# Row, norm and last biases summed in the dense stage, added to the rows by the second attention layer

## The chip, the cores and the metric

The kernel runs on one core of one Trainium2 chip. The metric is the device time of an execution in microseconds (us). Engines are named as in the profile: PE (TensorE matmul) and PEld (its weight load), DVE (VectorE), ACT (ScalarE), POOL (GpSimd), SP (SyncE, which here only issues transfers). A name with q behind it (SPq, ACTq) is the part of an engine that issues.

## The reference

The input is x, 10000 rows of 512, with 2500 random edges and a self loop at each node. With LN for a layer norm without weights:

```
xn  = LN(x)
h   = relu(gat(xn, W1, b1));  h = relu(gat(h, W2, b2))     # 4 heads of 256, softmax over a node's edges
gnn = h @ Wfc + bfc
mix = linear_attention(xn) @ out_w.T + out_b + xn          # 8 heads, elu + 1 features, its own norm inside
s   = x + gnn + mix
out = s + moe(LN(s))                                       # 8 experts, 2 chosen per row, a capacity limit
```

So a row of s takes, beside the products, four things known early or constant: x, xn (the residual of the mix), bfc and out_b.

## The kernel before

All is float32; products are split into a high and a low part and done as three matmuls. Rows go in 79 tiles of 128. Each engine has its own program in each stage, and semaphores set the order; the loops are unrolled by two, with `p` the buffer of the pair.

**Dense stage** (`tiles_in`). For each tile: load x; DVE takes mean and variance (L612 to L623); ACT normalises to `xn` (L552); PE turns it (L699) into a PSUM bank, `pst`, that is the same bank as `psh0`, the first bank of the product; ACT copies the turned tile as the high part (L559), DVE makes the low part (L628). PE multiplies by W1 (36 matmuls) and by the weights of keys and values (12), L707, and adds the key features of the tile before into sums (L717). ACT empties the three product banks into `h_rows` (L572). From the keys ACT makes an exponential and a relu (L577, L578), DVE the features (L639, L642), their running sum (L645), then the low parts of xn (L653) and of the features (L649). In each body DVE first does the statistics of the next tile, then the work listed; ACT first normalises the next tile and then empties the banks; PE does both products, the turn of the next tile, then L717. SP only loads x, two buffers, each freed by a normalisation.

**Attention layers** (`gat_items`, twice). Some 82 items, tiles of nodes with up to 64 edges each. POOL gathers edge rows (L995), DVE and ACT form the softmax (L1143 to L1171, L1050 to L1053), PE gathers weighted rows (L1241), DVE combines (L1181), PE turns the result (L1249), ACT applies bias and relu (L1064) and the high part (L1071), DVE and POOL the low parts (L1136, L1008), and PE multiplies (L1255). In the second layer the product has one bank of 512 columns per item, in turn `psh0` and `psh1`, which ACT copies out at the end of its body (L1102); SP stores it to `gnn_out` (L981). SP also loads the state of the item three ahead (L959) and waits in its program order for each.

**Tail** (`tail_groups`). 20 groups of four tiles, in rounds that overlap three stages of three groups: queries of group r, the mix of group r-1, the experts of group r-2. Here x is loaded again; ACT scales and shifts it (`rows`, L1656: x times 1 plus its scale plus its shift, from the saved statistics, which is x plus xn times the saved root), POOL adds the rows of `gnn_out` (L1603) and the biases (L1605) into `g_x_sum`, and DVE adds this to the mix product in PSUM (`summed`, L1757) with statistics behind it (L1759, L1761). DVE's program for a round is: queries' division and features (L1730, L1737), the choice of experts (`choose`, L1829 to L1857) between the second and third feature, gates (L1864 to L1876), norms (L1741, L1745, L1750), `summed`, results (L1767). PE's L1917 (`measure`) needs the four features of the group.

Of the kernel before, what the change touches and what calls it, by code (L numbers as in the profile page):

```python
# [106 lines left out]
def build(nc, x, src, dst, W1, as1, ad1, b1, W2, as2, ad2, b2, Wfc, bfc, qkv_w, qkv_b, out_w, out_b,  # L107
# [5 lines left out]
    xtt = nc.dram_tensor("x_norm_t_parts", (NPAD, 2 * D), f32)  # L113
    slots = nc.dram_tensor("slot_table", (NITEMS * SLOTS, 1), i32)
    keep = ExitStack()
    with keep:
# [17 lines left out]
        dram = dict(h1t=h1t, h2t=h2t, yt=yt, slots=slots, xtt=xtt)  # L134
        with ExitStack() as st:
            wq = st.enter_context(nc.sbuf_tensor("wq", [P, 2, KD, D], f32r))
            with ExitStack() as first:
                sem = semaphores(nc, first)
                pre = dict(w1=first.enter_context(nc.sbuf_tensor("w1_stage", [P, KD, ROW], f32)),
                           qkv=first.enter_context(nc.sbuf_tensor("qkv_stage", [P, 12, D], f32)),  # L140
                           att=first.enter_context(nc.sbuf_tensor("att_rep", [P, 2, HC], f32)),
                           loaded=sem("weights_loaded"), src=dict(w1=W1, qkv=qkv_w, att=(as1, ad1)))
                edges(nc, K, pre, src, dst, dram)
                dense_in(nc, K, pre, wq, x, qkv_b, gamma, beta, dram)
            gat(nc, K, 1, b1, W2, as2, ad2, dram["h1t"], dram["h2t"], dram)
            gat(nc, K, 2, b2, Wfc, None, None, dram["h2t"], dram["yt"], dram)
            tail(nc, K, wq, x, bfc, out_w, out_b, Wr, br, fW1, fb1, fW2, fb2, out, dram)
# [204 lines left out]
def dense_in(nc, K, pre, wq, x, qkv_b, gamma, beta, dram):  # L352


    with ExitStack() as st:
        def sb(name, shape, dt=f32):
            return st.enter_context(nc.sbuf_tensor(name, shape, dt))

        w1 = sb("w1", [P, 2, KD, ROW], f32r)
        wkv = sb("wkv", [P, 2, KD, 2 * D], f32r)  # L360
        bkv = sb("bkv", [P, 2 * D])
        with ExitStack() as prep:
            weights_in(nc, K, pre, prep, w1, wkv, bkv, wq, qkv_b, gamma, beta)
        tiles_in(nc, K, st, w1, wkv, bkv, x, dram)
# [103 lines left out]
def tiles_in(nc, K, st, w1, wkv, bkv, x, dram):  # L468
    def sb(name, shape, dt=f32):
# [18 lines left out]
    one = sb("one_column", [P, 1])  # L488
    gt = sb("x_by_k", [P, KD, D])
# [20 lines left out]
    def _(e):  # L510
        with e.Fori(0, TRIPS) as t:
            it = e.snap(t)
            for p in range(2):
                i = it * 2 + p
                e.wait_ge(S["xn_ready"], i + 1)
                e.dma_start(xb[:, p, :], x[bass.ds(i * P, P), :]).then_inc(x_in[p], 16)
        e.wait_ge(S["xn_ready"], NT)
        e.dma_start(xb[0:LAST, 0, :], x[(NT - 1) * P:N, :]).then_inc(x_in[0], 16)
        e.wait_ge(x_in[0], 16 * (TRIPS + 1))

# [86 lines left out]
    def _(e):  # L607
# [22 lines left out]
        def body(i, it, p, ahead=True):  # L630
# [35 lines left out]
        low(0, 0)  # L666
        low_rows(0, 0)
# [88 lines left out]
A_STEPS = 14  # L756
A_START = 9


def gat(nc, K, layer, bias, W, att_s, att_d, table, result, dram):  # L760
# [4 lines left out]
    with ExitStack() as st:  # L765
# [4 lines left out]
        gat_items(nc, K, st, layer, w, bcol, table, result)  # L770
# [116 lines left out]
def gat_items(nc, K, st, layer, w, bcol, table, result):  # L887
# [43 lines left out]
    ho = sb("next_rows", [P, 2, OW])  # L931
    psb, psp, psa0, psa1, pst, psh0, psh1, psh2 = (ps(n) for n in ("ps_b", "ps_p", "ps_a0", "ps_a1", "ps_t", "ps_h0", "ps_h1", "ps_h2"))
# [19 lines left out]
    def _(e):  # L952

        for p in range(2):
            e.sem_inc(h_out[p], 16)
# [4 lines left out]

        load(0, 0)
        load(1, 1)
        e.wait_ge(S["combined"], 2)
        load(2, 0)
        n = pairs(e)
        with e.Fori(0, n) as tt:
            it = e.snap(tt)
            for p in range(2):
# [11 lines left out]
                wait_apart(e, h_out[1 - p], it * 16 + (16, 32)[p], S["ended"])  # L980
                e.dma_start(res[bass.ds(t * P, P), :], ho[:, p, :]).then_inc(h_out[p], 16)  # L981
        for p in range(2):
            wait_apart(e, h_out[p], n * 16 + 16, S["ended"])
# [54 lines left out]
    def _(e):  # L1038
# [3 lines left out]
        e.sem_inc(S["h0_taken"], 1 if first else 2)  # L1042
# [37 lines left out]
        with e.Fori(0, n) as tt:  # L1080
            it = e.snap(tt)
            for p in range(2):
# [16 lines left out]
                else:  # L1099
                    e.wait_ge(S["h0_done"], i + 3)  # L1100
                    e.wait_ge(h_out[p], it * 16 + 16)
                    e.activation(ho[:, p, :], (psh0, psh1)[p][:, :], ACT.Copy).then_inc(S["h0_taken"], 1)  # L1102

    @block.vector
    def _(e):
# [89 lines left out]
        with e.Fori(0, n) as tt:  # L1195
            it = e.snap(tt)
            c.base, c.n = e.snap(it * start + (start + before)), 0
            for p in range(2):
# [3 lines left out]
                first_low(i, p)  # L1202
                softmax_exponents(i + 2, it + 1, p, base[1])
# [6 lines left out]
            assert c.n == start, (c.n, start)  # L1210

# [95 lines left out]
def tail(nc, K, wq, x, bfc, out_w, out_b, Wr, br, fW1, fb1, fW2, fb2, out, dram):  # L1307

    with ExitStack() as st:
        def sb(name, shape, dt=f32):  # L1310
# [4 lines left out]
                 b2=sb("expert_b2", [GROWS, D], f32r), ks=sb("ksum_by_head", [P, KD, 32]), bias=sb("bias_rep", [P, D]),  # L1315
                 br=sb("router_b_rep", [P, GT, NE]), b1=sb("expert_b1_c", [P, 2]), sel=sb("expert_rows", [GROWS, 2 * P], f32r),
                 head=sb("head_rows", [P, D], f32r), part=sb("low_rows", [P, 1]),
                 xs=sb("x_scale", [P, NG * GT]), xc=sb("x_shift", [P, NG * GT]),
                 tri=sb("earlier_b", [P, P], bf16), one=sb("ones_bf", [P, P], bf16), i8=sb("iota_8", [P, NE]))
        with ExitStack() as prep:  # L1320
            tail_weights(nc, K, prep, T, bfc, out_w, out_b, Wr, br, fW1, fb1, fW2, fb2)
        tail_groups(nc, K, st, T, wq, x, out, dram)


def tail_weights(nc, K, st, T, bfc, out_w, out_b, Wr, br, fW1, fb1, fW2, fb2):
# [9 lines left out]
    ob = sb("out_b_rep", [P, D])  # L1335
# [27 lines left out]
    def _(e):  # L1363
        e.dma_start(T["bias"][:, :], bfc.rearrange("(o c) -> o c", o=1).to_broadcast([P, D])).then_inc(act_in, 16)
        e.dma_start(ob[:, :], out_b.rearrange("(o c) -> o c", o=1).to_broadcast([P, D])).then_inc(act_in, 16)
# [8 lines left out]
        e.wait_ge(act_in, 64)  # L1374
# [53 lines left out]
    def _(e):  # L1428
# [17 lines left out]
        e.wait_ge(act_in, 64)  # L1446
# [9 lines left out]
        c.mark(e.tensor_tensor(T["bias"][:, :], T["bias"][:, :], ob[:, :], ALU.add))  # L1456
# [8 lines left out]
def tail_groups(nc, K, st, T, wq, x, out, dram):  # L1465
# [8 lines left out]
    xb, yb, xn3, ob = (sb(n, [P, GT, D]) for n in ("g_x_sum", "g_y", "g_zn", "g_out"))  # L1474
# [26 lines left out]
    names = ("q_done q_ready qrelu_ready dve_apart chain_b chain_r sum_a sum_b sum_ready m_done m_taken rs_ready "  # L1501
# [4 lines left out]
    x_in, x_in2, y_in, t_in, stored = (sem("t_" + n) for n in ("x_in", "x_in2", "y_in", "turned_in", "stored"))  # L1506
# [41 lines left out]
    def _(e):  # L1548
        HALF = REST - 1

# [12 lines left out]
        def load(r):  # L1563
# [4 lines left out]
            e.wait_ge(S["sum_ready"], r * GT + 2 * GT)  # L1568
            e.dma_start(yb[:, 0:REST if last else GT, :], tiles(y, r, 0, REST if last else GT)).then_inc(y_in, 16)
            e.wait_ge(S["z_ready"], r * GT + 2 * GT)  # L1570
            e.dma_start(xb[:, 0:HALF, :], tiles(x, r, 0, HALF)).then_inc(x_in, 16)
            if last:
                e.dma_start(xb[0:LAST, HALF, :], x[(NT - 1) * P:N, :]).then_inc(x_in2, 16)
            else:
                e.dma_start(xb[:, HALF:GT, :], tiles(x, r, HALF, GT)).then_inc(x_in2, 16)
# [6 lines left out]
        for s in (x_in, x_in2, y_in):  # L1582
            e.wait_ge(s, 16 * NG)
# [3 lines left out]
    def _(e):  # L1587
        apart = S["pool_apart_t"]
        e.sem_inc(S["sum_ready"], 2 * GT)
# [38 lines left out]
    def _(e):  # L1628
# [23 lines left out]
        def rows(u, js):  # L1652
            wait_apart(e, x_in, u * 16 + 16, S["act_apart_t"])
            wait_apart(e, x_in2, u * 16 + 16, S["act_apart_t"])
            for j in js:
                e.activation(xb[:, j, :], xb[:, j, :], ACT.Identity, bias=T["xc"][:, bass.ds(u * GT + j, 1)],  # L1656
                             scale=T["xs"][:, bass.ds(u * GT + j, 1)]).then_inc(S["sum_a"], 1)

        def body(r, p, on):
# [11 lines left out]
            if b:  # L1671
                rows(u, (0, 1))
# [6 lines left out]
            if b:  # L1679
                rows(u, (2, 3))  # L1680
# [28 lines left out]
    def _(e):  # L1709
# [353 lines left out]
```

## Time and profile before

| | us |
|---|---|
| median of 3 runs (4142.32 to 4151.56) | 4150.14 |
| the profiled execution, its own time | 4146.5 |
| its span in the trace | 4144.9 |

| engine | busy us | share |
|---|---|---|
| PE | 3755.7 | 91% |
| PEld | 3151.0 | 76% |
| DVE | 2543.4 | 61% |
| ACT | 2116.1 | 51% |
| POOL | 1192.6 | 29% |

| transfer on SP | KB | us to land (median) |
|---|---|---|
| dense stage: x rows | 256 | 2.6 |
| second layer: store to `gnn_out` | 256 | 2.0 |
| layers: state rows | 520 | 3.6 |
| tail: x rows, two per group | 512 | 3.8 |
| tail: rows of `gnn_out` | 1024 | 7.6 |

The dense stage runs from about 152 to 1106 us, the first attention layer from 1168, the second ends at 3132, and the tail's groups run from 3165 to the end. In the lines below a row is: start, length, engine, line, operation, what it writes and reads, count, and in square brackets how long the engine was idle before it and who ended that. Matmul rows are pipelined, so lengths of a run of matmuls overlap with the next row. In the list of groups, the number after the bar is the busy time of the group in us and then the mean of one in ns.

### The profile page before, as it was taken

What the parts mean: (1) busy time and instruction counts of PE and PEld (TensorE: products, weight loads), DVE (VectorE), ACT (ScalarE), POOL (GpSimd) and SP (SyncE); (2) the same over time, 40 slices, a digit from 0 to 9 for tenths busy, and PEclk for the clock granted to TensorE, in tenths of its full rate; (3) what the DMA queues carried; (4) which work ended last, traced back from release to release, by engine and by line L of the source; (5) the groups of instructions that cost most, each with busy time, mean ns of one, the idle gap of its engine ahead of it and who ended that gap; (6) DMA issues with size and microseconds to landing.
All of it is one profiled execution on the core that took longest, in us unless ns stands there. A gap on an engine that the chain in (4) does not pass through costs nothing. (4 is left out here: it accounts for less than half of the span.)

```text
span 4144.9 us, 76792 instructions
## 1 busy us (share of the span) xinstructions
PE 3755.7 (91%) x20508; PEld 3151.0 (76%) x20508; DVE 2543.4 (61%) x7400; ACT 2116.1 (51%) x5215; POOL 1192.6 (29%) x1524
## 2 busy tenths in 40 slices
PE   2799999999659999999999688888995999999997
PEld 1599999999659999999999566666664677777775
DVE  9654444454565555555555477777774676777675
ACT  0466666666434444444444466666663444444442
POOL 0333330000132222222222233333332444444442
PEclk9999999999879999999999799999998999999998
DMA  1133333323212222222222222222223333333321
GB/s 63 57 114 112 109 113 115 114 112 115 100 57 85 86 88 80 88 86 86 88 82 86 88 97 96 94 97 96 92 97 110 122 111 111 116 116 111 111 101 39
DMA packets 224349, 398.12 MB, mean 96 GB/s; under 512 B 32794, under 2 KB 114842, under 8 KB 224314
## 3 DMA queue, kind: packets, MB, share of 16 engines
q1 hardware_dynamic: 177306, 271.66, 19.2%
q10 hardware_dynamic: 25184, 84.56, 5.2%
q0 software_dynamic: 21824, 41.50, 3.4%
q8 instruction: 14, 0.23, 0.0%
q14 instruction: 21, 0.17, 0.0%
HBM read 253.23 MB, written 167.66 MB: 102 GB/s over the span
## 5 line engine op out<-in xcount | busy, mean ns | idle before, releaser
L1255 PE MATMUL ps_h<-w_next,features_t_parts 128*128 128x346 f32 (+2 forms) x7680 | 1518.9, 347 | 74.1 <-DVE features_t_parts L1136 74.1
L1255 PEld LDWEIGHTS ps_h<-w_next,features_t_parts 128*128 128x128 f32 x7680 | 1246.7, 189 | 200.3 <-issue 91.4
L1064 ACT ACTIVATE features_t<-ps_t,bias_c 128x128 f32<-128x128 f32 x1296 | 370.7, 369 | 338.6 <-PE ps_t L1249 331.8
L1008 POOL TENSOR_TENSOR features_t_parts<-features_t,features_t_parts 128x512 fp32r<-128x512 f32 x160 | 206.0, 1288 | 1015.4 <-ACT features_t_parts L1071 1015.4
L707 PE MATMUL ps_h<-w,x_norm_t 128*128 128x346 f32 x2844 | 466.6, 321 | 1.6 <-DVE x_norm_t L628 1.6
L707 PEld LDWEIGHTS ps_h<-w,x_norm_t 128*128 128x128 f32 x2844 | 458.2, 189 | 8.4 <-issue 1.9
L1050 ACT ACTIVATE weights_steep<-ps_b,exponent_shifts 128x64 f32<-128x64 f32 x656 | 215.2, 328 | 407.9 <-DVE exponents L1156 407.9
L1181 DVE SCALAR_TENSOR_TENSOR state<-state,base_scale,ps_a 128x256 f32<-128x256 f32 x648 | 267.8, 476 | 44.2 <-PE ps_a L1241 43.7
L1143 DVE TENSOR_REDUCE edge_max<-ps_b 128x4 f32<-128x256 f32 x164 | 69.2, 422 | 326.4 <-PE ps_b L1225 326.4
L1899 PE MATMUL ps_rot<-g_xn_t,wq 128*128 128x512 f32 x960 | 248.6, 410 | 12.3 <-DMA g_xn_t<-x_norm_t_parts 12.3
L628 DVE TENSOR_TENSOR x_norm_t<-ps_h,x_norm_t 128x512 fp32r<-128x512 f32 x79 | 54.7, 692 | 308.0 <-ACT x_norm_t L559 308.0
L717 PE MATMUL ps_g<-k_feat_parts,x_norm_parts 128*128 128x512 f32 x960 | 240.8, 399 | 1.4 <-DVE k_feat_parts L649 1.4
L1932 PE MATMUL ps_rot<-mix_out_w,g_q_parts 128*128 128x512 f32 x960 | 237.1, 399 | 0.0
L707 PE MATMUL ps_k<-wkv,x_norm_t 128*128 128x512 f32 x948 | 233.4, 395 | 0.0
L1899 PEld LDWEIGHTS ps_rot<-g_xn_t,wq 128*128 128x128 f32 x960 | 182.4, 195 | 56.7 <-issue 14.2
L995 POOL DMA_INDIRECT edge_rows<-h_table,edge_index x166 | 180.3, 1086 | 145.2 <-POOL edge_index L991 144.6
L1051 ACT ACTIVATE weights_flat<-ps_b,exponent_shifts 128x64 f32<-128x64 f32 x656 | 218.2, 333 | 0.0
L1932 PEld LDWEIGHTS ps_rot<-mix_out_w,g_q_parts 128*128 128x128 f32 x960 | 177.8, 188 | 40.9 <-issue 0.8
L1071 ACT ACTIVATE features_t_parts<-features_t 128x512 fp32r<-128x512 f32 x322 | 205.8, 639 | 5.1
L1249 PE MATMUL ps_t<-ident,state 128*128 128x128 f32 x1296 | 200.5, 277 | 6.4 <-DVE state L1181 3.7
L707 PEld LDWEIGHTS ps_k<-wkv,x_norm_t 128*128 128x128 f32 x948 | 176.3, 188 | 34.4
L717 PEld LDWEIGHTS ps_g<-k_feat_parts,x_norm_parts 128*128 128x128 f32 x960 | 174.4, 188 | 36.2 <-DVE k_feat_parts L649 1.9
(354 smaller groups left out, 6338.7 us busy)
## 6 DMA issues: line engine op xcount, KB each, us to landing
state<-h_table SPq DMA_DIRECT2D x166, 520.0 KB, 3.6
h_table<-next_rows SPq DMA_DIRECT2D x80, 520.0 KB, 2.7
h_table<-h_rows ACTq DMA_DIRECT2D x79, 520.0 KB, 2.7
g_xn_t<-x_norm_t_parts SPq DMA_DIRECT2D x80, 512.0 KB, 5.9
x_norm_t_parts<-x_norm_t ACTq DMA_DIRECT2D x79, 512.0 KB, 3.5
gnn_out<-next_rows SPq DMA_DIRECT2D x80, 256.0 KB, 2.0
x_rows<-in_x_dram SPq DMA_DIRECT2D x78, 256.0 KB, 2.6
g_x_sum<-in_x_dram SPq DMA_DIRECT2D x39, 512.0 KB, 3.8
```

The source lines that it names most:

```text
L707: last = e.matmul(o, xt[:, p, a, k * P:(k + 1) * P], w[:, b, k, c0:c1], start=(k == 0 and n == 0), stop=(k == KD - 1 and n == 2))
L717: last = e.matmul(psg[k][:, :], xp[0:rows, p, a, k * P:(k + 1) * P], kp[0:rows, b, :], start=False, stop=(final and m == 2))
L1008: e.tensor_tensor(ft[:, p, 1, D:HC], ff[:, 1, :], ft[:, p, 0, D:HC].bitcast(f32), ALU.subtract).then_inc(S["second_ready"], 1)
L1050: e.activation(steep[:, h, :], psb[:, cols], ACT.Exp, bias=shift[:, h:h + 1])
L1051: last = e.activation(flat_e[:, h, :], psb[:, cols], ACT.Exp, bias=shift[:, HEADS + h:HEADS + h + 1], scale=0.2)
L1064: last = e.activation(ff[:, j, b * P:(b + 1) * P], pst[:, b * P:(b + 1) * P], ACT.Relu, bias=bcol[:, 4 * j + b:4 * j + b + 1])
L1071: e.activation(ft[:, p, 0, j * D:(j + 1) * D], ff[:, j, :], ACT.Copy).then_inc(S[("first_hi", "second_hi")[j]], 1)
L1181: last = e.scalar_tensor_tensor(state[:, 2 + p, head_at(h):head_at(h) + C], flat[:, bass.ds(o + head_at(h), C)], cs[:, h:h + 1], a, ALU.mu ...
L1249: last = e.transpose(pst[:, b * P:(b + 1) * P], state[:, 2 + p, chunk_at(k):chunk_at(k) + P], K["ident"][:, :])
L1255: last = e.matmul(out, ft[:, p, a, k * P:(k + 1) * P], w[:, b, k, c0:c1], start=(k == 0 and n == 0), stop=(k == KH - 1 and n == 2))
L1899: last = e.matmul(bank("q", j)[:, :], wq[:, w, k, j * P:(j + 1) * P], xt[:, m, k, :], start=(k == 0 and n == 0), stop=(k == KD - 1 and n = ...
L1932: last = e.matmul(bank("o", j)[:, :], qp[:, m, k, j * P:(j + 1) * P], T["mw"][:, w, k, :], start=(k == 0 and n == 0), stop=(k == KD - 1 an ...
```

## The change

The dense stage computes s without its products: DVE forms x + xn times the saved root, adds bfc + out_b (summed once at the start), and SP stores the 512 columns in a new table `x_sums`. The second layer loads these rows, and DVE adds them to the product as it leaves PSUM, in place of ACT's copy; the add of an item stands in DVE's body of the next item. The tail loads neither x nor the two biases, has no scaling on ACT and no adds on POOL, and `summed` reads the rows of `gnn_out` as loaded. The core of the diff:

```diff
 # dense stage, SP: two loads ahead, then load of tile i+2 and store of the sum of tile i
+                e.wait_ge(S["sum_ready"], i + 1)
+                e.dma_start(xb[:, p, :], x[bass.ds((i + 2) * P, P), :]).then_inc(x_in[p], 16)
+                keep_sum(i, p)
 # dense stage, DVE body
             e.tensor_tensor(ksum[0:rows, :], ksum[0:rows, :], kf[0:rows, :], ALU.add).then_inc(S["k_summed"], 1)
             if ahead:
+                sums(i + 1, it if p == 0 else it + 1, 1 - p)
                 low_rows(i + 1, 1 - p)
+        def sums(i, it, p):
+            e.wait_ge(s_out[p], it * 16 + 16)
+            e.wait_ge(S["xp_hi"], i + 1)
+            c.link(e.scalar_tensor_tensor(sx[:, p, :], xn[:, :], sq[:, 1:2], xb[:, p, :], ALU.mult, ALU.add))
+            e.tensor_tensor(sx[:, p, :], sx[:, p, :], bias[:, 0, :], ALU.add).then_inc(S["sum_ready"], 1)
 # second layer, SP: behind the store of item i
+                if not first:
+                    load_sums(i + 2, p)
 # second layer, ACT
-                    e.wait_ge(S["h0_done"], i + 3)
-                    e.wait_ge(h_out[p], it * 16 + 16)
-                    e.activation(ho[:, p, :], (psh0, psh1)[p][:, :], ACT.Copy).then_inc(S["h0_taken"], 1)
 # second layer, DVE body
+        def summed(i, it, p):
+            e.wait_ge(S["h0_done"], i + 2)
+            e.wait_ge(h_out[p], it * 16 + 16)
+            e.wait_ge(sums_in[p], it * 16 + 16)
+            e.tensor_tensor(ho[:, p, :], (psh0, psh1)[p][:, :], sx[:, p, :], ALU.add).then_inc(S["h0_taken"], 1)
                 first_low(i, p)
+                if not first:
+                    summed(i, it, 1 - p)
                 softmax_exponents(i + 2, it + 1, p, base[1])
 # tail, SP
-            e.wait_ge(S["sum_ready"], r * GT + 2 * GT)
+            e.wait_ge(S["z_ready"], r * GT + 2 * GT)
             e.dma_start(yb[:, 0:REST if last else GT, :], tiles(y, r, 0, REST if last else GT)).then_inc(y_in, 16)
-            e.dma_start(xb[:, 0:HALF, :], tiles(x, r, 0, HALF)).then_inc(x_in, 16)
 # tail, POOL (four times per group) and ACT (four times per group)
-                    e.tensor_tensor(xb[:, j, :], xb[:, j, :], yb[:, j, :], ALU.add).then_inc(S["sum_b"], 1)
-                    e.tensor_tensor(xb[:, j, :], xb[:, j, :], T["bias"][:, :], ALU.add).then_inc(S["sum_ready"], 1)
-                e.activation(xb[:, j, :], xb[:, j, :], ACT.Identity, bias=T["xc"][:, bass.ds(u * GT + j, 1)],
-                             scale=T["xs"][:, bass.ds(u * GT + j, 1)]).then_inc(S["sum_a"], 1)
 # tail, DVE
-            e.tensor_tensor(z[:, p, j, :], bank("o", j)[:, :], xb[:, j, :], ALU.add).then_inc(S["z_ready"], 1)
+            e.tensor_tensor(z[:, p, j, :], bank("o", j)[:, :], yb[:, j, :], ALU.add).then_inc(S["z_ready"], 1)
```

Before the loop the dense stage's DVE adds the two biases (loaded by SP) and forms the first sum; the tail's preparation on DVE loses three small operations on the statistics and the add of the biases.

## Rows read from the trace of the kernel before

**Rows 1.** Stage windows: stretch, length, engines' busy us (instructions), granted clock, DMA share, GB/s.

```profile
700.00:1000.00 300.00, 300.00 (x1642) 272.24 (x1641) 149.55 (x409) 199.42 (x307) 0.00 (x0) 1.00 0.30 113
2500.00:2700.00 200.00, 179.95 (x920) 131.77 (x919) 151.85 (x543) 126.09 (x438) 70.08 (x105) 1.00 0.30 97
3500.00:3800.00 300.00, 290.14 (x1336) 215.33 (x1335) 211.13 (x493) 136.19 (x209) 132.33 (x110) 0.98 0.32 112
```

**Rows 2.** Timeline of the dense stage, one tile and the end of another.

```profile
653.46 0.60 ACT L559 ACTIVATE x_norm_t<-ps_h 128x512 fp32r<-128x512 f32 x1 [1.07 <-PE ps_h L699]
...
662.88 1.41 ACT L572 ACTIVATE h_rows<-ps_h,stat 128x346 f32<-128x346 f32 x3
...
664.56 0.60 PE L699 MATMUL ps_h<-ident,x_norm 128*128 128x128 f32 x4
...
665.19 0.60 ACT L559 ACTIVATE x_norm_t<-ps_h 128x512 fp32r<-128x512 f32 x1 [0.90 <-PE ps_h L699]
...
668.27 0.69 DVE L642 SCALAR_TENSOR_TENSOR k_feat<-k_exp,ps_k 128x512 f32<-128x512 f32 x1 [1.15 <-ACT ps_k L578]
...
669.00 0.69 DVE L645 TENSOR_TENSOR k_feat_sums<-k_feat_sums,k_feat 128x512 f32<-128x512 f32 x1
...
669.61 0.68 DVE L653 TENSOR_TENSOR x_norm_parts<-x_norm,x_norm_parts 128x512 fp32r<-128x512 f32 x1
...
671.65 0.18 DVE L614 BATCH_NORM_AGGREGATE mean_var<-bn 128x2 f32<-128x6 f32 x1 [0.15 <-DVE bn L612]
...
674.41 1.41 ACT L572 ACTIVATE h_rows<-ps_h,stat 128x346 f32<-128x346 f32 x3
...
676.27 0.60 PE L699 MATMUL ps_h<-ident,x_norm 128*128 128x128 f32 x4
```

**Rows 3.** Timeline of the weights' end and the dense stage's first tile.

```profile
137.66 2.74 DVE L460 SCALAR_TENSOR_TENSOR wq<-qkv_t,gamma_c,wq 128x512 fp32r<-128x512 f32 x4
...
158.60 0.81 ACT L552 ACTIVATE x_norm<-x_rows,stat 128x512 f32<-128x512 f32 x1 [0.54 <-DVE stat L623]
...
159.47 1.12 PE L699 MATMUL ps_h<-ident,x_norm 128*128 128x128 f32 x4 [1.76 <-ACT x_norm L552]
...
170.02 1.43 ACT L572 ACTIVATE h_rows<-ps_h,stat 128x346 f32<-128x346 f32 x3 [3.32 <-PE ps_h L707]
```

**Rows 4.** Groups by line in the tail, 3250 to 4060 us, 18 rounds.

```profile
L1851 DVE TENSOR_TENSOR r_first<-iota,r_index_f 128x32 f32<-128x32 f32 x18 | 22.9, 1275 | 0.6
L1848 DVE CAST r_index_f<-r_index 128x32 f32<-128x32 uint32 x18 | 21.3, 1181 | 0.6
...
L1837 DVE TENSOR_TENSOR r_probs<-r_exp,r_small 128x32 f32<-128x32 f32 x17 | 17.5, 1032 | 0.6
...
L1854 DVE TENSOR_TENSOR r_first<-r_first,r_second 128x32 f32<-128x32 f32 x18 | 3.4, 191 | 0.6
...
L1917 PE MATMUL ps_counts<-g_q,ksum_by_head 128*32 128x512 f32 x144 | 40.9, 605 | 0.0
```

**Rows 5.** Timeline of the tail, the first round and one of the steady ones.

```profile
3188.29 1.06 PE L1917 MATMUL ps_counts<-g_q,ksum_by_head 128*32 128x512 f32 x6
...
3482.95 1.30 POOL L1605 TENSOR_TENSOR g_x_sum<-g_x_sum,bias_rep 128x512 f32<-128x512 f32 x1
...
3485.22 2.54 PE L1917 MATMUL ps_counts<-g_q,ksum_by_head 128*32 128x512 f32 x8
...
3485.37 1.29 DVE L1737 SCALAR_TENSOR_TENSOR g_q<-g_q_exp,ps_rot 128x512 f32<-128x512 f32 x2
```

**Rows 6.** Timeline of the second attention layer.

```profile
3035.26 0.17 DVE L1127 CAST edge_logit_high<-edge_rows 128x4 fp32r<-128x4 f32 x1 [0.29 <-DMA edge_rows<-h_table,edge_index]
...
3038.18 1.28 POOL L1008 TENSOR_TENSOR features_t_parts<-features_t,features_t_parts 128x512 fp32r<-128x512 f32 x1 [3.74 <-ACT features_t_parts L1071]
...
3038.55 0.95 DVE L1146 COPY state<-state 128x4 f32 x1
```

**Rows 7.** Waits, 2300 to 3100 us: total us, times, longest us.

```profile
DVE edge_logit_high L1127 <- DMA edge_rows<-h_table,edge_index: 50.6, 76, 5.3
```

More of the change, by code:

```diff
@@ L488, in tiles_in @@
     one = sb("one_column", [P, 1])
+    sx = sb("x_sum", [P, 2, D])
+    bias = sb("last_biases", [P, 2, D])
     gt = sb("x_by_k", [P, KD, D])
@@ L510, in _, with keep_sum @@
     def _(e):
-        with e.Fori(0, TRIPS) as t:
+        def keep_sum(i, p):
+            e.dma_start(dram["xst"].ap()[bass.ds(i * P, P), :], sx[:, p, :]).then_inc(s_out[p], 16)
+        for p in range(2):
+            e.dma_start(xb[:, p, :], x[p * P:(p + 1) * P, :]).then_inc(x_in[p], 16)
+        for j, b in enumerate((bfc, out_b)):
+            e.dma_start(bias[:, j, :], b.rearrange("(o c) -> o c", o=1).to_broadcast([P, D])).then_inc(bias_in, 16)
+        with e.Fori(0, TRIPS - 1) as t:
             it = e.snap(t)
@@ L666, in _ @@
         low(0, 0)
+        for p in range(2):
+            e.sem_inc(s_out[p], 16)
+        e.wait_ge(bias_in, 32)
+        c.link(e.tensor_tensor(bias[:, 0, :], bias[:, 0, :], bias[:, 1, :], ALU.add))
+        sums(0, 0, 0)
         low_rows(0, 0)
@@ L769, in gat @@
             gat_weights(nc, K, prep, layer, w, bcol, bias, W, att_s, att_d, dram)
-        gat_items(nc, K, st, layer, w, bcol, table, result)
+        gat_items(nc, K, st, layer, w, bcol, table, result, dram["xst"])
 def gat_weights(nc, K, st, layer, w, bcol, bias, W, att_s, att_d, dram):
@@ L884, in _, with gat_items @@
             last.then_inc(turned, 1)
-def gat_items(nc, K, st, layer, w, bcol, table, result):
+def gat_items(nc, K, st, layer, w, bcol, table, result, sums):
     def sb(name, shape, dt=f32):
@@ L931, in gat_items @@
     ho = sb("next_rows", [P, 2, OW])
+    if not first:
+        sx = sb("x_sum_rows", [P, 2, D])
+        sums_in = [sem(f"sums_in{p}_") for p in range(2)]
     psb, psp, psa0, psa1, pst, psh0, psh1, psh2 = (ps(n) for n in ("ps_b", "ps_p", "ps_a0", "ps_a1", "ps_t", "ps_h0", "ps_h1", "ps_h2"))
@@ L954, in _ @@
         for p in range(2):
-            e.sem_inc(h_out[p], 16)
+            e.sem_inc(h_out[p], 16 if first or p == 0 else 32)
+        if not first:
+            e.sem_inc(sums_in[1], 16)
         def load(i, p):
@@ L959, in load, with load_sums @@
             e.dma_start(state[:, p, :], tab[bass.ds(t * P, P), :]).then_inc(loaded[p], 16)
+        def load_sums(i, p):
+            t = tile_of(e, i)
+            e.dma_start(sx[:, p, :], sums.ap()[bass.ds(t * P, P), :]).then_inc(sums_in[p], 16)
         load(0, 0)
         load(1, 1)
+        if not first:
+            load_sums(0, 0)
         e.wait_ge(S["combined"], 2)
         load(2, 0)
+        if not first:
+            e.wait_ge(S["h0_taken"], 2)
+            load_sums(1, 1)
         n = pairs(e)
@@ L978, in _ @@
                 e.sem_inc(S["ended"], 1)
-                wait_apart(e, h_out[1 - p], it * 16 + (16, 32)[p], S["ended"])
+                if first or p:
+                    wait_apart(e, h_out[1 - p], it * 16 + (16, 32)[p], S["ended"])
+                else:
+                    wait_apart(e, h_out[1], it * 16 + 32, S["ended"])
                 e.dma_start(res[bass.ds(t * P, P), :], ho[:, p, :]).then_inc(h_out[p], 16)
+                if not first:
+                    load_sums(i + 2, p)
         for p in range(2):
-            wait_apart(e, h_out[p], n * 16 + 16, S["ended"])
+            wait_apart(e, h_out[p], n * 16 + (16 if first or p == 0 else 32), S["ended"])
+            if not first:
+                wait_apart(e, sums_in[p], n * 16 + (16, 32)[p], S["ended"])
             wait_apart(e, loaded[p], n * 16 + (32, 16)[p], S["ended"])
@@ L1041, in _ @@
         e.sem_inc(S["f_ready"], 1)
-        e.sem_inc(S["h0_taken"], 1 if first else 2)
+        e.sem_inc(S["h0_taken"], 1)
         e.sem_inc(S["h1_taken"], 1)
@@ L1120, in _ @@
         e.tensor_scalar(absent[:, :, :], twin[:, :].unsqueeze(1).to_broadcast([P, HEADS, SLOTS]), NEG, None, ALU.mult).then_inc(S["neg_ready"], 1)
+        if not first:
+            c.link(e.memset(sx[:, 1, :], 0.0))
+            c.link(e.memset(psh1[:, :], 0.0))
         before = c.n
+        def summed(i, it, p):
[3 more added lines that the diff above has]
+            e.tensor_tensor(ho[:, p, :], (psh0, psh1)[p][:, :], sx[:, p, :], ALU.add).then_inc(S["h0_taken"], 1)
         def prepare(i, it, p):
@@ L1202, in _ @@
                 first_low(i, p)
+                if not first:
+                    summed(i, it, 1 - p)
                 softmax_exponents(i + 2, it + 1, p, base[1])
@@ L1210, in _ @@
             assert c.n == start, (c.n, start)
+        if not first:
+            summed(e.snap(n * 2), n, 1)
     @block.tensor
@@ L1304, with tail @@
 GROWS = 96
-def tail(nc, K, wq, x, bfc, out_w, out_b, Wr, br, fW1, fb1, fW2, fb2, out, dram):
+def tail(nc, K, wq, out_w, Wr, br, fW1, fb1, fW2, fb2, out, dram):
     with ExitStack() as st:
@@ L1462, in _, with tail_groups @@
         e.wait_ge(p_taken, KD)
-def tail_groups(nc, K, st, T, wq, x, out, dram):
+def tail_groups(nc, K, st, T, wq, out, dram):
     def sb(name, shape, dt=f32):
@@ L1473, in tail_groups @@
     GN = GT * P
-    xb, yb, xn3, ob = (sb(n, [P, GT, D]) for n in ("g_x_sum", "g_y", "g_zn", "g_out"))
+    yb, xn3, ob = (sb(n, [P, GT, D]) for n in ("g_y", "g_zn", "g_out"))
     z = sb("g_z", [P, 2, GT, D])
@@ L1581, in _ @@
         load(FULL)
-        for s in (x_in, x_in2, y_in):
-            e.wait_ge(s, 16 * NG)
+        e.wait_ge(y_in, 16 * NG)
         e.wait_ge(t_in, 16 * GT * NG)
@@ L1670, in body @@
                 query(r, 0)
-            if b:
-                rows(u, (0, 1))
             if a:
```

76 lines of the change are left out of this document (29 added, 47 removed).

## The prediction

> **What bounds the kernel now.** I read the stage windows first, then one period of each stage on the timeline, then the groups by line. The windows [rows 1] give three regimes. In the dense stage (700 to 1000 us) TensorE (PE) is busy 300.00 of 300 us and VectorE (DVE) 149.55: PE sets the pace, a tile costs one PE period. In the second attention layer (2500 to 2700) PE is busy 179.95 of 200 and waits in every item. In the tail (3500 to 3800) PE is busy 290.14 of 300, with waits on DVE. The granted clock is 0.98 to 1.00 in all three.
>
> The half-busy DVE of the dense stage misleads. One tile follows a ring [rows 2]: PE turns x (L699, 664.56), ScalarE (ACT) takes it (L559, 665.19), DVE its low part, ACT the exponentials, DVE L642 (668.27), L645 (669.00), L653 (669.61), L649, then the statistics of the next tile, ACT normalises (L552), ACT empties ps_h (three L572, end 674.41 + 1.41 = 675.82), and only then may PE turn the next tile, because that goes into the bank ps_h0. L572 stands behind L552 on ACT, so it inherits DVE's lateness. PE turns again at 676.27: the period is 11.71 us. From L559's start (665.19) to L572's end (675.82) is 10.63; the turn takes 0.63 up to L559 (664.56 to 665.19); and where PE did wait for ACT, it began 0.06 after ACT's end (L552 ends at 158.60 + 0.81 = 159.41, L699 starts at 159.47 [rows 3]). The ring is thus 10.63 + 0.63 + 0.06 = 11.32 long: slack 0.39. In the tile before, L559 at 653.46 and L572's end at 662.88 + 1.41 = 664.29 give 10.83, ring 11.52, slack 0.19 [rows 2]. The two alternate; the mean slack is 0.29 us.
>
> **Dense stage.** `sums` puts two DVE operations between L645 and L653, inside this ring. The first (scalar_tensor_tensor, both tensors in SBUF) is priced by the four L460, 2.74/4 = 0.69 [rows 3]; the second, linked to it, is an add like L653, 0.69. In the stream an operation starts 0.61 after an independent one (L645 to L653) and 0.73 after one it depends on (L642 to L645) [rows 2], so the two add 0.73 + 0.61 = 1.34 us. The waits of `sums` are old by then: the store of two tiles back, and the x_norm copy that `low_rows` waits for anyway. Queued behind them are L653, L649, the statistics, then L552, L572 and PE. With 0.29 of cover the period becomes 11.71 + 1.34 - 0.29 = 12.76, or 1.05 per tile. There are 79 tiles, 78 turn-to-turn steps, and the first is not bound this way: ACT there idles 3.32 before L572 [rows 3] against 1.34 + 0.73 for the one add of the biases and the first sum. So 77 x 1.05 = **81 us later**. Bounds: slack 0.39 everywhere 77 x 0.95 = 73, slack 0.19 77 x 1.15 = 89; with 0.10 more in the link, such as stands before L614 (0.15 idle [rows 2], where L645 follows L642 after 0.04), 97.
>
> On SP the load of x for tile i+2 now waits for the sum of tile i instead of the norm of tile i. It has more than a period until its statistics, where such a load lands in 2.6 us (the transfers in the table ahead); the 79 stores of 256 KB, 2.0 us each like those of the second layer, stand behind it and are waited for two tiles later. I cost them at nothing: the period covers both.
>
> A rule of the Trainium skill (TensorE: Matmul & The Clock Gate, HAM oscillation) says idle gaps of PE can bring the lower clock back. The second layer already has PE idle 20 of 200 us in pieces every item and holds 1.00 [rows 1]; that is why this rival gets little below.
>
> **Second layer.** ACT loses one copy per item and DVE gains one add out of PSUM, about 0.69 like the evacuations, placed between L1136 and the edge maxima. In this place DVE is being held up now: L1146 writes 128x4 and takes 0.95 us, ending at 3039.50 just as GpSimd's (POOL) L1008 ends (3038.18 + 1.28 = 3039.46) [rows 6]. The new add, with one operand in PSUM, falls into that held time: L1146 would be reached 0.6 later, at about 3039.15, and still end near 3039.5. What is left over meets DVE's wait for the gathered edge rows, 50.6 us in 76 items [rows 7], 0.67 each. I take 0. Bounds: 5 gained, a tenth of that wait, should the freed ACT let L1008 start and end sooner; lost, if only a short wait such as the 0.29 before L1127 [rows 6] covers it in every second item, 39 x (0.69 - 0.29) = 16. The whole 0.69 in all 79 items (55) is a rival below. SP stores an item about 1 us later than now, then loads sums for two items on; the state load behind these two issues waits for `combined`, which DVE reaches only after the add, so it is not passed by anything. DMA is 0.30 busy [rows 1], and the loads of sums replace those of x in the tail one for one.
>
> **Tail.** Per group go four ACT scalings, eight POOL adds of 1.30 us and two x loads; the load of y waits for `z_ready` instead, half a round later, and is needed some 30 us after. ACT and POOL do not set the round. The adds do hold up DVE: r_first (L1851, 1275 ns), the cast L1848 (1181) and r_probs (L1837, 1032) against 191 for L1854, of the same size with POOL quiet [rows 4]; on the timeline L1605 runs from 3482.95 to 3484.25 [rows 5], and L1851, begun inside it, ends with it. The excess is 1.08 + 0.99 + 0.84 = 2.91 us per group, and it goes with the adds.
>
> What is it worth? DVE reaches the last two L1737 only at 3485.37, so PE's L1917, begun at 3485.22, stretches to 2.54 [rows 5]; its mean is 40.9/18 = 2.27 per group [rows 4]. Three quarters of it, unhindered, took 1.06 (3188.29 [rows 5]); the quarters overlap, so I take 1.06 for all. 2.91 us earlier, the two L1737 end at 3485.37 + 1.29 - 2.91 = 3483.75, ahead of PE. Gain 1.21 x 18 = 22 us, and 0.7, as L653, for the bias add that stood in DVE's program before the first group: **22.5 us earlier**. Bounds: quarters that do not overlap fully, 1.41, give 15; and a few us where PE waits for the choice in the last groups, 27. Next late is what is late now: DVE's reciprocal and results before L1924. That stretch has none of the eight adds in it and stays. The Trainium skill (SBUF — State Buffer, Who interferes with whom) adds who is set free: a VectorE instruction with two SBUF inputs and a GpSimd instruction that reads SBUF exclude each other, one with a PSUM input is not held. By that rule the second layer's new add is not held by L1008 either, and the two sums of the dense stage cost their bare 1.34; no run so far shows either.
>
> **The sum**, against the profiled execution's own 4146.5 us: 4146.5 + 81 - 22.5 + 0 = **4205 us**, 1.4% slower. The median of the runs shown, 4150.14, is 3.6 above that execution, well inside the range; I do not shift for it.
>
> **Rivals.**
> *The sum hides in DVE's idle time* (not slower). DVE is free half the stage [rows 1]. If the ring had 1.34 of slack the dense stage would cost nothing: 4146.5 - 22.5 = 4124. It decides at a slack of 1.04, where 77 x (1.34 - 1.04) = 23 is what the tail returns. For it: PE has no idle time now, so nothing shows the ring's length directly. Against: each link of rows 2 starts where the last ended, and the idle piece stands before the low part, waiting for the turn itself.
> *The second layer's add is not absorbed*: 79 x 0.69 = 55 more, 4260. For it: DVE sits on the way from gathered rows to PE. Against: rows 6 and 7.
> *The tail returns nothing*, since the wait moves to another late step: 4228. For it: DVE is the later engine at the round's end anyway. Against: L1917 stands in PE's own row, with no cover.
> *The clock falls in the dense stage*: a tile's PE work of 11.7 at half speed is 11 us more, 77 x 11 = 850, about 5000. Against: rows 1.
>
> **Chances.** Forecast 0.74, hidden 0.06, not absorbed 0.10, nothing back 0.09, clock 0.01. The forecast's own ends are 4146.5 + 73 - 27 - 5 = 4187 and 4146.5 + 97 - 15 + 16 = 4244; the third rival lies inside. I give 4183 to 4244 as the range. A change within 0.2% (8 us) is what a measurement of this kernel can hardly tell from none: it needs the slack to lie near 1.0, 0.03. Faster is the hidden case, 0.06; slower the rest, 0.91.
>
> **What would show it.** Dense: PE's period 12.8 us, PE idle about 1 us before each L699 with ACT's L572 as its releaser; if it stays 11.7, the first step is wrong. Tail: L1851, L1848 and L1837 near 190 ns, L1917 near 1.1 per group, the round 1.2 shorter. Second layer: about 9.6 per item as now, L1146 short again behind the new add.

## The result and the profile after

The changed kernel takes 4222.48 us (median of 4 runs, 4216.87 to 4226.06) against 4148.46 for the kernel before beside it: a ratio of 1.0179, 95% interval 1.0161 to 1.0197. It is slower, as forecast, by 74 us in the medians where 58.5 were forecast. Its profiled execution took 4225.48, 79 more than that of before (4146.5). What each stage contributes is read from these two executions. The three stages share the loss out otherwise than forecast, so they are read first.

Stage windows of the changed kernel, columns as in [rows 1]:

```profile
700.00:1000.00 300.00, 276.14 (x1483) 244.28 (x1481) 164.80 (x418) 180.19 (x281) 0.00 (x0) 1.00 0.34 122
...
2600.00:2800.00 200.00, 178.30 (x906) 130.46 (x905) 148.27 (x556) 112.70 (x409) 71.49 (x103) 0.99 0.38 121
3600.00:3900.00 300.00, 291.47 (x1400) 218.97 (x1402) 200.27 (x527) 125.17 (x194) 72.12 (x63) 1.00 0.31 95
```

In the dense stage PE now idles 24 of 300 us, where it idled not at all, and its clock stays at 1.00; in the tail the clock has risen from 0.98 to 1.00.

**Dense stage.** The timeline of one tile, which answers [rows 2]: L731 is the turn (L699 before), L592 the emptying of ps_h (L572), L675 and L676 the two new operations.

```profile
638.87 0.63 PE L731 MATMUL ps_h<-ident,x_norm 128*128 128x128 f32 x4 [1.11 <-ACT h_rows L592]
639.53 0.60 ACT L579 ACTIVATE x_norm_t<-ps_h 128x512 fp32r<-128x512 f32 x1 [0.81 <-PE ps_h L731]
...
643.33 0.69 DVE L665 TENSOR_TENSOR k_feat_sums<-k_feat_sums,k_feat 128x512 f32<-128x512 f32 x1
643.94 0.75 DVE L675 SCALAR_TENSOR_TENSOR x_sum<-x_norm,norm_roots,x_rows 128x512 f32<-128x512 f32 x1
644.72 0.69 DVE L676 TENSOR_TENSOR x_sum<-x_sum,last_biases 128x512 f32<-128x512 f32 x1
645.33 0.68 DVE L680 TENSOR_TENSOR x_norm_parts<-x_norm,x_norm_parts 128x512 fp32r<-128x512 f32 x1
...
650.14 1.40 ACT L592 ACTIVATE h_rows<-ps_h,stat 128x346 f32<-128x346 f32 x3
651.69 0.63 PE L731 MATMUL ps_h<-ident,x_norm 128*128 128x128 f32 x4 [0.93 <-ACT h_rows L592]
```

From turn to turn it takes 12.82 (638.87 to 651.69), for the tile after it 13.01: 12.92 in the mean, 1.21 more than 11.71. PE waits about 1 us ahead of every turn, and the releaser is L592. First turn to last it is 160.9 to 1168.7 us, before 159.5 to 1075.0: **92.3 us more**.

**Second layer.** Its first low part on DVE (L1136, now L1196) starts at 2451.8 and its last at 3237.8, before at 2355.9 and 3122.0: **19.9 us more**, where none were forecast. The same instruction over the layer, first in the kernel before, then in the changed one (ns min/median/max, first and last start):

```profile
L1136 DVE TENSOR_TENSOR features_t_parts<-features_t,features_t_parts x80: 691/693/695, 2355.9 to 3122.0; 128x512 fp32r<-128x512 f32 x80
```

```profile
L1196 DVE TENSOR_TENSOR features_t_parts<-features_t,features_t_parts x80: 691/692/1783, 2451.8 to 3237.8; 128x512 fp32r<-128x512 f32 x80
```

The median is the same; the maximum is not. Seven of the 80 take 1.68 to 1.78 us. This is one of them on the changed kernel's timeline (L1062 is POOL's low part of the second half, L1008 before), with an ordinary item ahead of it:

```profile
2483.37 0.69 DVE L1196 TENSOR_TENSOR features_t_parts<-features_t,features_t_parts 128x512 fp32r<-128x512 f32 x1 [0.45 <-issue]
...
2483.98 0.68 DVE L1181 TENSOR_TENSOR next_rows<-ps_h,x_sum_rows 128x512 f32<-128x512 f32 x1
2484.12 1.22 PEld L1319 LDWEIGHTS ps_h<-w_next,features_t_parts 128*128 128x128 f32 x6 [0.84 <-DVE features_t_parts L1196]
2484.12 1.66 PE L1319 MATMUL ps_h<-w_next,features_t_parts 128*128 128x512 f32 x6 [0.64 <-DVE features_t_parts L1196]
2484.37 1.29 POOL L1062 TENSOR_TENSOR features_t_parts<-features_t,features_t_parts 128x512 fp32r<-128x512 f32 x1 [3.21 <-ACT features_t_parts L1125]
...
2493.61 1.26 POOL L1062 TENSOR_TENSOR features_t_parts<-features_t,features_t_parts 128x512 fp32r<-128x512 f32 x1 [3.23 <-ACT features_t_parts L1125]
2493.71 1.71 DVE L1196 TENSOR_TENSOR features_t_parts<-features_t,features_t_parts 128x512 fp32r<-128x512 f32 x1 [1.10 <-issue]
2495.34 0.68 DVE L1181 TENSOR_TENSOR next_rows<-ps_h,x_sum_rows 128x512 f32<-128x512 f32 x1
...
2495.55 2.92 PE L1319 MATMUL ps_h<-w_next,features_t_parts 128*128 128x512 f32 x6 [2.38 <-DVE features_t_parts L1196]
```

In the ordinary item DVE starts first. In the other POOL starts 0.10 us first, DVE's operation takes 1 us longer and ends 0.55 after POOL's, and PE waits 2.38 us for it. Its six matmuls then take 2.92 instead of 1.66: the granted clock has fallen, as the windows around them show (before the wait, at it, and after):

```profile
2485.00:2493.00 8.00, 7.71 (x42) 5.57 (x40) 5.70 (x24) 5.11 (x20) 2.74 (x5) 1.00 0.46 151
2494.00:2498.00 4.00, 2.45 (x6) 1.82 (x6) 3.41 (x12) 0.31 (x2) 0.87 (x1) 0.61 0.17 66
2498.00:2506.00 8.00, 8.00 (x36) 5.71 (x35) 4.28 (x15) 3.59 (x16) 2.07 (x4) 0.77 0.37 108
```

**Tail.** From the first spread (L1924, now L1953) to the last it takes 3311.1 to 4144.1, before 3196.9 to 4066.1: **36.2 us less**, where 22.5 were forecast. The groups over 18 rounds, which answer [rows 4]:

```profile
L1946 PE MATMUL ps_counts<-g_q,ksum_by_head 128*32 128x512 f32 x144 | 19.2, 605 | 0.0
L1880 DVE TENSOR_TENSOR r_first<-iota,r_index_f 128x32 f32<-128x32 f32 x18 | 3.5, 192 | 0.6
L1866 DVE TENSOR_TENSOR r_probs<-r_exp,r_small 128x32 f32<-128x32 f32 x18 | 3.4, 191 | 0.6
...
L1877 DVE CAST r_index_f<-r_index 128x32 f32<-128x32 uint32 x18 | 3.3, 181 | 0.6
```

All three DVE operations are at their bare length, and L1946 takes 19.2/18 = 1.07 per group instead of 2.27. PE's other wait in a round, for DVE's results (`g_out`) ahead of the spread, is shorter too; it alternates between 1.33 and 1.04 in the kernel before and between 1.09 and 0.88 in the changed one. One such wait of each:

```profile
3554.24 2.39 PE L1924 MATMUL ps_rot<-g_norm_parts,head_rows 128*128 128x512 f32 x4 [1.33 <-DVE g_out L1767]
```

```profile
3566.98 2.09 PE L1953 MATMUL ps_rot<-g_norm_parts,head_rows 128*128 128x512 f32 x4 [1.09 <-DVE g_out L1796]
```

### The profile page after: what moved, and what is told of

It reads as the page before. It is cut to its first block and busy times, and to the rows that moved or that the text cites. A ratio compares the mean times of both kernels' runs of the same rounds, so it can differ in the third digit from the quotient of the medians.

```text
span 4223.9 us, 77210 instructions
## 1 busy us (share of the span) xinstructions
PE 3751.0 (89%) x20508; PEld 3138.8 (74%) x20508; DVE 2586.6 (61%) x7638; ACT 2019.6 (48%) x5055; POOL 1005.4 (24%) x1364
## 5 line engine op out<-in xcount | busy, mean ns | idle before, releaser
L1062 POOL TENSOR_TENSOR features_t_parts<-features_t,features_t_parts 128x512 fp32r<-128x512 f32 x160 | 215.1, 1344 | 979.2 <-ACT features_t_parts L1125 979.2
L648 DVE TENSOR_TENSOR x_norm_t<-ps_h,x_norm_t 128x512 fp32r<-128x512 f32 x79 | 54.6, 691 | 291.1 <-ACT x_norm_t L579 291.1
```

Source lines behind the costliest of these rows:

```text
L1062: e.tensor_tensor(ft[:, p, 1, D:HC], ff[:, 1, :], ft[:, p, 0, D:HC].bitcast(f32), ALU.subtract).then_inc(S["second_ready"], 1)
```

## The experiments

**The dense sums moved.** 

> The changed kernel, with one thing moved: the two VectorE operations of a tile's sum stand one step later, where VectorE waits 3.7 us per tile for the turned rows (x_norm gets a second buffer, the root comes from the saved statistics). Theory (the sums cost because they stand in the ring, 1.21 us per tile): the tile goes back to 11.7 us, 77 x 1.21 = 93 less, about 4130 us, 18 under the kernel before. Rival (VectorE's time, the added stores or the later load of x cost, wherever the sums stand): about 4222, as the changed kernel. In between, about 4160, if only the part after the ring's slack is freed.

```diff
             e.tensor_copy(ho[:, p, DEN:ROW], ...).then_inc(S["den_ready"], 1)
+            sums(i, it, p)
             if ahead:
                 low(i + 1, 1 - p)
...
             if ahead:
-                sums(i + 1, it if p == 0 else it + 1, 1 - p)
                 low_rows(i + 1, 1 - p)
```

Measured 4126.55 us, ratio to before 0.9946 [0.9929, 0.9962]: 96 under the changed kernel. The window over the same stretch of its dense stage:

```profile
700.00:1000.00 300.00, 300.00 (x1641) 272.28 (x1640) 185.76 (x461) 199.33 (x307) 3.95 (x6) 1.00 0.37 136
```

And its timeline, with the two sums in their new place (L648 is the low part behind them):

```profile
661.60 0.17 DVE L654 COPY h_rows<-den 128x4 f32 x1
661.84 0.75 DVE L675 SCALAR_TENSOR_TENSOR x_sum<-x_norm,stat,x_rows 128x512 f32<-128x512 f32 x1
...
662.62 0.69 DVE L676 TENSOR_TENSOR x_sum<-x_sum,last_biases 128x512 f32<-128x512 f32 x1
...
665.58 0.69 DVE L648 TENSOR_TENSOR x_norm_t<-ps_h,x_norm_t 128x512 fp32r<-128x512 f32 x1 [2.26 <-ACT x_norm_t L579]
```

PE is busy 300 of 300 again, though DVE does 36 us more in this stretch than in [rows 1] and the stores and loads are those of the changed kernel. From the first turn to the last it takes 915 us, as before the change. Even behind the sums DVE idles 2.26. So it is the place that costs, not DVE's time or the transfers.

**One of the two operations.** 

> The changed kernel without the add of the last biases to each tile's sum (left out of the computation); the first of the two operations stays in the ring. Theory (ring with about 0.19 of slack; in the trace the two operations put 1.38 between L665 and L680 where 0.61 stood, and without the second and its link 0.61 of these remain): a tile costs 0.61 - 0.19 = 0.42 over 11.71, so 0.77 x 77 = 59 less, about 4163. Rival (both operations share the cost evenly): 46 less, 4176. Rival (stores and loads cost, not VectorE): 4222.

```diff
-            c.link(e.scalar_tensor_tensor(sx[:, p, :], xn[:, :], sq[:, 1:2], xb[:, p, :], ALU.mult, ALU.add))
-            e.tensor_tensor(sx[:, p, :], sx[:, p, :], bias[:, 0, :], ALU.add).then_inc(S["sum_ready"], 1)
+            e.scalar_tensor_tensor(sx[:, p, :], xn[:, :], sq[:, 1:2], xb[:, p, :], ALU.mult, ALU.add).then_inc(S["sum_ready"], 1)
```

Measured 4163.61 us, 1.0035 [1.0022, 1.0047]. Two turns on its timeline:

```profile
649.32 0.63 PE L730 MATMUL ps_h<-ident,x_norm 128*128 128x128 f32 x4 [0.23 <-ACT h_rows L592]
661.61 0.63 PE L730 MATMUL ps_h<-ident,x_norm 128*128 128x128 f32 x4 [0.39 <-ACT h_rows L592]
```

PE waits 0.23 and 0.39 where it waited about 1. The period here is 12.29, the next one 12.10; without the first step the mean is 12.20, against 11.72 in the kernel before and 12.92 in the changed one. The operation that is left puts 1.27 between L665 and the low part where 0.61 stood: 0.66 more, of which 0.48 shows in the period and 0.18 was covered. The two together put in 1.39, of which 1.20 shows and 0.19 was covered. Beyond this slack, what is put into the ring is paid in full on every tile.

**POOL's low part behind DVE's.** 

> The changed kernel, with one wait added in the second layer: GpSimd's low part of the second half (L1062) starts only when VectorE's low part of the first half (L1196) has ended. Theory (7 items in which GpSimd starts first and holds VectorE for 1.0 us, after which PE's clock falls, make the whole 20 us of the second layer): no L1196 over 0.7 us, the layer 18 to 20 shorter, about 4203. Rival (the add itself stands on the path, 0.25 per item): no change, about 4222, or later, since GpSimd starts up to 0.7 later in every item.

```diff
             wait_apart(e, S["second_hi"], i + 1, S["pool_apart"])
+            if not first:
+                wait_apart(e, S["first_ready"], i + 2, S["pool_apart"])
```

Measured 4209.77 us, 1.0150 [1.0133, 1.0167]: 13 under the changed kernel. The low part on DVE over the second layer of this kernel:

```profile
L1198 DVE TENSOR_TENSOR features_t_parts<-features_t,features_t_parts x80: 691/693/695, 2449.5 to 3220.8; 128x512 fp32r<-128x512 f32 x80
```

No low part is held, and the layer takes 771.3 us from its first to its last, 14.7 less. The expectation of 18 to 20 was too high: 5 us over the 766.1 of before are left.

**ScalarE kept busy.** 

> The changed kernel, with ScalarE in the second layer kept as busy as before: in the place of the removed evacuation it copies a constant to an unused buffer, 128x512. Theory (the removed copy lets ScalarE and so GpSimd come about 0.55 us earlier against VectorE, and that makes the two low parts meet): GpSimd starts 0.8 to 1.7 us after L1196 again, no L1196 over 0.7 us, the layer 13 to 18 shorter, 4204 to 4210. Rival (the new add delays VectorE against GpSimd): the lead stays at 0.3 and 1.1, about 4222.

```diff
+                else:
+                    e.wait_ge(S["h0_done"], i + 3)
+                    e.activation(unused[:, :].rearrange("p (a b) -> p a b", a=4), K["ident"][:, :].unsqueeze(1).to_broadcast([P, 4, P]), ACT.Copy)
```

Measured 4211.78 us, 1.0153 [1.0137, 1.0168]. On the timeline, one ordinary item of the changed kernel, then one of this kernel (its lines are L1200 and L1063):

```profile
2656.17 0.69 DVE L1196 TENSOR_TENSOR features_t_parts<-features_t,features_t_parts 128x512 fp32r<-128x512 f32 x1 [1.09 <-issue]
2656.55 1.46 POOL L1062 TENSOR_TENSOR features_t_parts<-features_t,features_t_parts 128x512 fp32r<-128x512 f32 x1 [3.24 <-ACT features_t_parts L1125]
```

```profile
2650.39 0.69 DVE L1200 TENSOR_TENSOR features_t_parts<-features_t,features_t_parts 128x512 fp32r<-128x512 f32 x1 [1.10 <-issue]
2651.21 1.29 POOL L1063 TENSOR_TENSOR features_t_parts<-features_t,features_t_parts 128x512 fp32r<-128x512 f32 x1 [3.70 <-ACT features_t_parts L1126]
```

POOL follows DVE by 0.82 instead of 0.38, no low part is held, and the layer takes 774.9 us, 11 less, a little short of the 13 to 18 expected. Work that computes nothing made the kernel 11 us faster: the copy taken from ACT is what let POOL overtake. The new add is in both kernels, so it is not enough to cause the meetings; no run removes the copy without putting in the add.

**Tail, without the adds on POOL.** 

> The kernel before, without the eight GpSimd adds of a group in the tail (y and the last biases are left out of the sum; the four ScalarE scalings and the loads stay). Theory (GpSimd's adds hold VectorE, VectorE is late at L1737, PE's L1917 stretches from 1.06 to 2.27 and now and then the clock falls behind the later wait for g_out): L1917 at 1.07, the round 1.2 shorter, 22 us less, and 10 more if the six falls of the clock go too: about 4117 to 4127. Rival (ScalarE's scalings delay the query's pieces and so L1737): L1917 stays at 2.27, about 4148.

```diff
-                    e.tensor_tensor(xb[:, j, :], xb[:, j, :], yb[:, j, :], ALU.add).then_inc(S["sum_b"], 1)
-                    e.wait_ge(S["sum_b"], u * GT + j + 1)
-                    e.tensor_tensor(xb[:, j, :], xb[:, j, :], T["bias"][:, :], ALU.add).then_inc(S["sum_ready"], 1)
+                    e.sem_inc(S["sum_b"], 1)
+                    e.sem_inc(S["sum_ready"], 1)
```

Measured 4117.47 us, 0.9931 [0.9915, 0.9948]. The time is that of the theory. Its groups are shown beside those of the next kernel.

**Tail, without the scalings on ACT.** 

> The kernel before, without the four ScalarE scalings of a group in the tail (scale and shift of the x rows are left out; GpSimd's eight adds and the loads stay). Theory (GpSimd's adds hold VectorE): L1917 stays near 2.3 per group, no change, 4149 within 8; the adds may start earlier and meet other VectorE instructions, 10 either way. Rival (ScalarE's scalings delay the query's pieces): L1917 near 1.1, about 4120.

```diff
-                e.activation(xb[:, j, :], xb[:, j, :], ACT.Identity, bias=T["xc"][:, bass.ds(u * GT + j, 1)],
-                             scale=T["xs"][:, bass.ds(u * GT + j, 1)]).then_inc(S["sum_a"], 1)
+                e.sem_inc(S["sum_a"], 1)
```

Measured 4117.78 us, 0.9929 [0.9914, 0.9945]: the rival's time. Groups by line over 20 rounds, first of the kernel without the adds, then of that without the scalings (in both a line stands one lower than in before: L1916 is L1917):

```profile
L1736 DVE SCALAR_TENSOR_TENSOR g_q<-g_q_exp,ps_rot 128x512 f32<-128x512 f32 x80 | 53.4, 686 | 98.1 <-ACT ps_rot L1649 95.9
L1916 PE MATMUL ps_counts<-g_q,ksum_by_head 128*32 128x512 f32 x160 | 23.4, 605 | 2.1 <-DVE g_q L1736 2.1
...
L1847 DVE CAST r_index_f<-r_index 128x32 f32<-128x32 uint32 x20 | 3.6, 181 | 0.7
```

```profile
L1916 PE MATMUL ps_counts<-g_q,ksum_by_head 128*32 128x512 f32 x160 | 23.4, 605 | 2.1 <-DVE g_q L1736 2.1
L1847 DVE CAST r_index_f<-r_index 128x32 f32<-128x32 uint32 x20 | 19.7, 983 | 0.7
L1836 DVE TENSOR_TENSOR r_probs<-r_exp,r_small 128x32 f32<-128x32 f32 x20 | 11.9, 596 | 0.7
...
L1850 DVE TENSOR_TENSOR r_first<-iota,r_index_f 128x32 f32<-128x32 f32 x20 | 3.8, 192 | 0.7
```

My theory said that L1917 would stay at 2.3 without the scalings. It fell to 23.4 us over 20 rounds in both kernels, from 45.1 before, and from the third round on it takes 1.07 per group, as in the changed kernel. The adds still hold DVE without the scalings (983 and 596 ns), but not r_first: begun earlier, they are over by then. The excess is 0.80 + 0.40 = 1.2 per group instead of 2.9, and that no longer reaches PE. The rival's own mechanism does not stand either: without the adds L1736 still waits 95.9 us for ACT, and L1916 is short all the same. What made PE late was the two together: adds that hold DVE, and scalings that put them off into the choice of the experts. Taking out either is enough to undo this. It is not the whole of the tail's gain: from the first spread to the last these kernels take 843 us, 26 less than before and 10 more than the changed kernel, and the waits for `g_out` are still 1.33 and 1.04.

**Both edits.** 

> The changed kernel with both edits: the dense sums in VectorE's idle time, and GpSimd's low part in the second layer behind VectorE's. If the two costs are independent, the time is that of sums_in_idle less what pool_after_dve gave back, 4127 - 13 = 4114 us, 0.8% under the kernel before; no L1196 over 0.7 us, second layer about 771 from its first to its last low part, tile 11.7. Rival (with the dense sums moved the second layer's meetings fall otherwise and there is nothing left to give back): 4127.

The edits are those of `sums_in_idle` and `pool_after_dve` together. Measured 4115.37 us, 0.9929 [0.9915, 0.9942], 107 under the changed kernel and faster than both kernels. The low part over its second layer:

```profile
L1197 DVE TENSOR_TENSOR features_t_parts<-features_t,features_t_parts x80: 691/692/694, 2356.6 to 3123.8; 128x512 fp32r<-128x512 f32 x80
```

It takes 767.2 us, 1 more than before, and the last turn of the dense stage stands at 1075.1, where it stood before the change. The two costs are independent within the noise (4114 was expected if so); the tail's gain is what stays.

## Why the prediction was right in sign and 17 us short of the time

The forecast sum was 81 + 0 - 22.5 = 58.5; the traces show 92 + 20 - 36 and some 3 in between, 79. Two terms were too small and one was missed. That the time lies inside the range is in part luck: 20 and 36 lie outside the bounds given for their own stages (at most 16 lost, at most 27 gained), and their errors have opposite signs.

*Dense stage, 81: mechanism right, term mis-sized.* The ring, the releaser and the idle time of PE are as forecast. Of the 0.16 missing per tile, 0.05 lies in the sum (L675 takes 0.75 where [rows 3] gave 0.69; L665 to L680 is 2.00 us, 1.39 over the 0.61 of [rows 2]), and about 0.1 in the ring's closing links: PE starts 0.15 after L592's end (650.14 + 1.40 to 651.69), where I took 0.06 from the first tile, and the turn leads L579 by 0.66 instead of 0.63. 77 x 0.16 = 12. The slack was 0.18 to 0.19 rather than 0.29; the smaller of my two slacks was the right one.

*Second layer, 0: this step failed*, and its bounds of -5 to +16 did not hold the 20. The add was absorbed, as argued, but for a few us: with the meetings away the layer is 1 and 5 us longer than the 766.1 of before, and 9 where ACT copies for nothing; unchanged, it takes 762.0 to 766.1 in three kernels. L1146 (now L1206) fell from 0.53 to 0.37 us in the mean, so it is held less. What I priced as a gain ("should the freed ACT let L1008 start and end sooner") is the loss. ACT came 0.5 us sooner, L1008 with it, and L1008 ran 0.3 behind L1136 in every second item instead of 0.8; in seven items it was ahead. The seven holds make 7.3 us, and the granted clock, summed over the layer as (1 - clock) x time without its first microseconds, loses 15.4 us instead of 5.1: together 17.6 of the 20. The holds come back, the clock's share varies. `sums_in_idle` and `one_sum_op`, whose second layer is the same, have seven holds each (6.8 and 7.0 us), lose 11.9 and 6.8 to the clock and take 783.7 and 775.1 us, so over the 766.1 of before the layer costs 9 to 20, and 20 is the upper end. The rows were at hand: [rows 6] has L1008 holding L1146, the DVE operation behind L1136. I asked only whether the new add would be held, not how close behind L1136 the holder starts.

On that question the Trainium skill (SBUF — State Buffer, Who interferes with whom) is borne out: a VectorE operation with at most one SBUF input does not contend with GpSimd, outside its 2-port modes, which an add of two tensors (tensor_tensor) does not have. The new add has its other input in PSUM. All 81 of the new add took 676 to 691 ns, and 35 of them began while L1062 was running, such as this one:

```profile
2536.13 1.53 POOL L1062 TENSOR_TENSOR features_t_parts<-features_t,features_t_parts 128x512 fp32r<-128x512 f32 x1 [3.24 <-ACT features_t_parts L1125]
2536.43 0.68 DVE L1181 TENSOR_TENSOR next_rows<-ps_h,x_sum_rows 128x512 f32<-128x512 f32 x1
```

The same section says that issue order decides who blocks; L1196 and L1062 show it, 1.71 against 0.69 with POOL 0.10 ahead, and 1.46 for POOL with DVE 0.38 ahead.

*Tail, -22.5: mechanism half right, term too small.* L1946 returned 1.20 x 18 = 21.6, as worked out. That the excess on DVE comes from the adds alone was wrong in part (the scalings time them), without effect on the sum, since both go. Two terms were missing. "That stretch has none of the eight adds in it and stays" failed: the waits for `g_out` fell from 32.9 to 29.2 us over the 20 rounds, 3.7 less. What shortened them stays open; in the two kernels that leave out only the adds or only the scalings they are 33.0 and 32.9. Another 10.2 came from PE's clock: past the tail's first two rounds, in which it falls in both kernels alike, it fell six times behind the wait for `g_out` in the kernel before, and not once in the changed one. The three make 35.5 of the 36.2. One of the six falls, at 3554:

```profile
3550.00:3554.00 4.00, 2.92 (x13) 2.04 (x11) 3.47 (x9) 1.73 (x3) 1.92 (x2) 1.00 0.70 262
3554.00:3558.00 4.00, 3.65 (x13) 2.60 (x13) 2.97 (x5) 1.59 (x3) 1.47 (x3) 0.67 0.03 11
3558.00:3562.00 4.00, 4.00 (x22) 3.37 (x21) 2.57 (x4) 2.10 (x5) 2.85 (x3) 0.91 0.61 251
```

The 0.98 of the third window in [rows 1] is four of these falls. I read it and did not ask what it was, so the clock's share in the tail stood at nothing. How much of the 10.2 the change brought, and how much is chance, stays open: with waits for `g_out` as long as before, the kernel without the adds and that without the scalings have two such falls each, and of the five other kernels with the tail of the changed one, three have one and two have none. With these falls that tail takes 833 to 838 us, so 36 is the upper end of its gain.

*The rivals.* None came. The sum did not hide until it was moved; the second layer lost 20 and not 55, and by another mechanism; the tail returned its time; and the dense stage held 1.00, with PE idle 24 of 300 us.

## What to carry over

An engine that is idle half the time can still set the pace: look for the place in its stream where the ring does not pass, and put the new work there. A cheaper engine upstream is not free of cost: if it releases two engines that exclude each other, the one off the path may overtake the one on it. Here one wait that set their order returned 13 us. A granted clock of 0.98 in a stage is a row to take apart: in the tail before, a fall cost 1.7 us, more than the wait of 1.0 to 1.6 ahead of it.

## What the hardware showed

In the second layer and the tail each fall of PE's clock goes to 0.50 (the window from 3556 to 3558 us of the kernel before), the lower of the two levels (1.2 of 2.4 GHz), and loses 1.7 us or twice that. In the changed second layer the falls cost 10.3 us more than before, the holds themselves 7.3. The length of the wait ahead does not decide it alone: in the changed second layer six of the seven waits of 2.35 to 2.47 us were followed by a fall and one of the others, of 1.37; before, three of 39 waits of about 1.37 were. In the tail before, falls stood behind waits of 1.04 and 1.05 as well as 1.33 and 1.56, while the tail after, with waits of 0.88 to 1.09, has none past its second round. What decides among equal waits stays open.
